# A causal convolution on Trainium2: the carry's matmul of each channel as one 64x64 tile of the array, outputs kept four groups at a time

## The chip, the cores and the metric

The kernel runs on all 8 cores of one Trainium2 chip (two dies of four cores). Every core runs the same program; nothing is exchanged between cores. The metric is the device time of the slowest core in microseconds, the median of several runs.

## What is computed

The reference has two blocks over a sequence of 8192 rows of 512 channels. The second is a feed-forward block with expert-mixed weights; the change does not touch it. The first is a state-space layer, cut here to what matters:

```python
x_in = x @ in_W.T + in_b
u = jnp.swapaxes(x_in, 1, 2)                      # channels by time
dtA = A * dt[:, None]                             # 512 channels x 32 complex states
K = jnp.exp(dtA[:, :, None] * jnp.arange(Lseq))
k = 2.0 * jnp.einsum('hn,hnl->hl', Ceff, K).real  # one filter per channel
y = irfft(rfft(u, n) * rfft(k, n), n)[..., :Lseq] # causal convolution, 8192 long
y = y + u * D_skip[:, None]
```

then a gelu, a gated linear unit and an output projection. Each core computes the convolution for the whole sequence and all 512 channels.

## The kernel before

The convolution is done in chunks: 8192 times are 64 chunks (CH) of 128 (P). For one channel the output of a chunk is a 128x128 Toeplitz matrix of the filter's first 128 taps, applied to the chunk, plus what the 32 complex states at the chunk's start still give, a product with a table of powers. Four channels (Q) make a group, 128 groups (G) the whole. `project_and_powers` makes the tables of powers (128 rows by 2 by 128 for each group, in DRAM), and the weights of the taps. `convolve`, from line 696 on, has these steps, in pairs of groups (PAIR, 64 pairs in all):

- `turn(n)` (L780): PE transposes the power tables of a pair. `copy_v` (L857): ACT copies them out of PSUM.
- `take_in(n)` (L795): 16 matmuls give the states that each chunk adds; `keep_x` (L867): ACT copies them to `states`.
- `make_taps(k)` (L809), every second pair: the filter taps of four groups, in the PSUM tile `kp`, two banks. `save_taps`: ACT copies them to `first_taps` in four pieces of four partitions (L883), adds the skip weight (L887) and writes them to DRAM (L895).
- The scan over the 64 chunks, on DVE (L968 to L975), for a batch of 32 groups at a time.
- `spread(n)` (L910): ACT copies the scanned states of a pair to `carry`, 8 copies of 32 partitions. Channel q of a group goes to 64 rows (real and imaginary part of 32 states) at `N * (q % 2 * 2)`, so channels 0 and 1 lie in rows 0 to 63 and 64 to 127 of one pair, 2 and 3 in the same rows of the other. The stationary operand has 128 columns: 64 for the chunks of the even channel and 64 for the odd; the blocks that mix the two are zero.
- `give_out(n)`: for each group and each of its two channel pairs, two matmuls of the taps with 64 output columns each (L828, 128 rows of contraction, output in PSUM partitions 0 to 63 or 64 to 127), then one matmul of the carry on the whole array (L833), accumulated over both. `yp` has three slots (YR) of one PSUM bank, a slot for each pair.
- `keep_y(n)` (L922): ACT copies a slot to `y_s` (two buffers), `save_y(n)` (L929) writes it to DRAM.

All matmuls here are f32; the trace shows two passes (two records) for each of them, one for a transpose.

What sets the order is the list `PHASES`, read by every engine:

```python
PHASES = [(0, None), (1, None), (2, 0), (3, 1), (None, 2), (None, 3)]
```

The first number is the batch of 32 groups (16 pairs) that is taken in, the second the batch that is given out. In this text the entries are phases 0 to 5: phases 0 and 1 only take in, 2 and 3 do both, 4 and 5 only give out. In a phase PE does, pair by pair, `give_out(n)`, `turn(n + 1)`, `make_taps`, `take_in(n)`; ACT does `keep_y(n)`, `spread(n + 2)`, `save_y(n)`, `copy_v(n + 1)`, `keep_x(n)` and a part of `save_taps`. SP loads, group by group, `pg_out` (powers, 128 KB, L756) and `taps` (the overlapping rows of the Toeplitz matrix, 256 KB, L759) into a ring of 5 slots (OR), and `pg_in` (128 KB, L746) into a ring of 8. `load_out(g)` waits until group g - 5 has been given out (`out_used`), and in phases 2 and 3 `load_in` stands behind it in the same queue.

PSUM has 8 banks: before, `vp` has 1, `xp` 2, `kp` 2 and `yp` 3. After the convolution all engines meet at a barrier; `glu_and_gate` (from line 994) starts by loading y from DRAM.

Of the kernel before, what the change touches and what calls it, by code (L numbers as in the profile page):

```python
# [21 lines left out]
P = 128  # L22
# [3 lines left out]
Q = P // N  # L26
# [30 lines left out]
def hold(eng, passed):  # L57

    eng.sem_inc(passed, 1)

# [13 lines left out]
def project_and_powers(nc, s, x_rev, in_WT, in_b, log_dt, C_re, C_im, log_A_real, A_imag, D_skip, u,  # L74
# [4 lines left out]
    with ExitStack() as ctx:  # L79
# [178 lines left out]
        def save(eng, groups, table, saved):  # L258

            for q in range(Q):  # L260
                for m in range(2):
                    rows = slice(N * (q % 2 * 2 + m), N * (q % 2 * 2 + m) + N)
                    eng.dma_start(powers_d[groups, rows, q // 2].rearrange("g n j -> n g j"),
                                  table[N * q:N * q + N, :, m]).then_inc(saved, 16)
# [6 lines left out]
        with nc.Block() as block:  # L271
# [41 lines left out]
            def _(dve):  # L313
# [197 lines left out]
                for q in range(Q):  # L511
                    for m, sign in enumerate((1.0, -1.0)):
                        to = N * (q % 2 * 2 + m)
# [182 lines left out]
def convolve(nc, s, u, scan_same, scan_cross, tap_weights, skip):  # L696
# [6 lines left out]
    with ExitStack() as ctx:  # L703
        sb, ps, sem = tensors(nc, s, ctx)
        XR, IR, OR, PAIR, CR, YR, YS = 2, 8, 5, 2, 2, 3, 2
# [6 lines left out]
        carry = sb("carry", [P, CR, 2, 2, CH, PAIR])  # L712
        y_s = sb("y_s", [P, YS, PAIR, 2, P])
# [5 lines left out]
        kp = ps("kp", [P, 2, QUADS, P])  # L719
        yp = ps("yp", [P, YR, PAIR, 2, P])  # L720
# [4 lines left out]
        cleared, carry_ready = sem("cleared"), sem("carry_ready")  # L725
# [13 lines left out]
        with nc.Block() as block:  # L739
# [30 lines left out]
            def _(pe):  # L770
# [12 lines left out]
                def take_in(n):  # L783
# [5 lines left out]
                    for j in range(PAIR):  # L789
                        for m in range(2):  # L790
                            at = (j * 2 + m) * CH
                            for q in range(Q):
                                rows = slice(N * q, N * q + N)
                                of = N * (q % 2 * 2 + m)
# [5 lines left out]
                def make_taps(k):  # L800
# [3 lines left out]
                    if k % QUADS == 0 and half >= 2:  # L804
                        pe.wait_ge(taps_copied, QUADS * (half - 1))
                    for pair in range(2):
                        for i in range(QUADS):
                            g = k * QUADS + i
                            last = nc.tensor.matmul(kp[N * i:N * i + Q, half % 2, k % QUADS], tap_weights[:, pair, g, :],  # L809
# [4 lines left out]
                def give_out(n):  # L814

                    if n >= YR:
                        pe.wait_ge(y_kept, n - YR + 1)
                    for j in range(PAIR):
                        g = n * PAIR + j
                        r = g % OR  # L820
                        pe.wait_ge(taps_loaded[r], 16 * (g // OR) + 16)
                        pe.wait_ge(pg_out_loaded[r], 16 * (g // OR) + 16)

                        for pair in range(2):

                            for h in range(2):
                                q = pair * 2 + h
                                nc.tensor.matmul(yp[CH * h:CH * h + CH, n % YR, j, pair], u[:, g * Q + q, :],  # L828
                                                 taps[:, r, q], start=True, stop=False, skip_group_check=True)

                            if j == 0 and pair == 0:
                                pe.wait_ge(carry_ready, n + 1)
                            last = nc.tensor.matmul(yp[:, n % YR, j, pair], carry[:, n % CR, pair].rearrange("p h c j -> p j (h c)")[:, j], pg_out[:, r, pair],  # L833
                                                    start=False, stop=True, skip_group_check=True)
# [16 lines left out]
            def _(act):  # L851
# [21 lines left out]
                def save_taps(half, part):  # L873
# [7 lines left out]
                    if part < QUADS:  # L881
                        rows = slice(N * part, N * part + Q)
# [1029 lines left out]
```

## Time and profile before

| | us |
|---|---|
| median of 3 runs (lowest, highest) | 1971.16 (1969.11, 2054.83) |
| the profiled execution, its own time | 1962.29 |
| its span, slowest core (core 1) | 1960.5 |
| spans of the eight cores | 1930.8 to 1960.5 |
| PE busy | 1625.9 (83% of the span) |
| DVE busy | 1244.3 (63%) |
| ACT busy | 896.6 (46%) |
| POOL busy | 528.2 (27%) |

How to read it: PE is TensorE's matmuls, PEld its weight loads, ACT is ScalarE, DVE VectorE, POOL GpSimd, SP SyncE (it only issues transfers). "Busy" is the time in which at least one instruction of the engine runs; matmuls on different tiles of the array overlap, so their number times their mean is more than the busy time. PEclk is TensorE's granted clock as a share of 2.4 GHz; it is either 1.2 or 2.4 at a moment. Times in the rows count from the start of the span of core 1. The convolution lies between 365 and 834 us.

### The profile page before, as it was taken

How to read it: one execution, taken by the hardware profiler on the slowest of the kernel's cores; microseconds unless marked ns; L12 is line 12 of the kernel's file. 1: busy time of each engine (PE TensorE's matmuls, PEld its weight loads, DVE VectorE, ACT ScalarE, POOL GpSimd, SP SyncE). 2: the span in 40 equal slices, each digit the busy share in tenths (PEclk: the TensorE clock that was granted, in tenths of full speed). 3: DMA queues.
4: the chain of work that ended last, by engine and by line, in shares of the span. 5: the costliest groups of instructions: out<-in, count | busy, mean ns of one | idle time of the engine just before them, and what ended most of it. 6: DMA issues, size and time to landing. Idle time of an engine off the chain costs nothing. (4 is left out here: it accounts for less than half of the span.)

```text
span 1960.5 us, 28826 instructions; the slowest of 8 cores (1930.8 to 1960.5 us)
## 1 busy us (share of the span) xinstructions
PE 1625.9 (83%) x9603; PEld 1229.6 (63%) x9603; DVE 1244.3 (63%) x3251; ACT 896.6 (46%) x1988; POOL 528.2 (27%) x669
## 2 busy tenths in 40 slices
PE   3997667566889999947999999999999995287887
PEld 3775545344555555536777777777777773166665
DVE  4887778279162620046667666677677763899985
ACT  5997667355766655442333333333333321132212
POOL 1323445300000000004433333334444441122213
PEclk9999777787887655568999999999999997588988
DMA  3222655566888887789755555555555411799991
GB/s 84 73 71 75 133 115 118 141 149 138 203 206 201 215 195 179 165 205 192 182 130 129 129 129 129 129 129 129 129 129 124 116 46 43 235 304 303 323 323 62
DMA packets 261843, 304.61 MB, mean 155 GB/s; under 512 B 18808, under 2 KB 179832, under 8 KB 261696
## 3 DMA queue, kind: packets, MB, share of 16 engines
q1 hardware_dynamic: 223472, 282.13, 56.7%
q10 hardware_dynamic: 37072, 18.28, 3.2%
q0 software_dynamic: 1152, 2.36, 0.5%
q8 instruction: 77, 1.26, 0.3%
q14 instruction: 70, 0.57, 0.1%
HBM read 266.53 MB, written 103.28 MB: 189 GB/s over the span
## 5 line engine op out<-in xcount | busy, mean ns | idle before, releaser
L1395 POOL TENSOR_TENSOR rstdc<-varc,minus_half 128x1 f32<-128x1 f32 x192 | 153.3, 799 | 885.5 <-DVE varc L1259 885.5
L69 PE MATMUL zp<-g_hi,gw_hi 128*128 128x512 f32 x512 | 208.3, 407 | 28.4 <-DVE gw_lo L1358 24.4
L69 PE MATMUL zp<-g_hi,gw_lo 128*128 128x512 f32 x512 | 204.1, 399 | 0.0
L69 PE MATMUL zp<-g_lo,gw_hi 128*128 128x512 f32 x512 | 204.1, 399 | 0.0
L833 PE MATMUL yp<-pg_out,carry 128*128 128x128 f32 x512 | 174.8, 436 | 29.2 <-ACT carry L910 29.2
L1739 DVE SCALAR_TENSOR_TENSOR mixed<-expert,gate,mixed 128x1024 f32<-128x1024 f32 x112 | 167.1, 1492 | 8.5 <-DMA expert<-tw_d 1.7
L833 PEld LDWEIGHTS yp<-pg_out,carry 128*128 128x128 f32 x512 | 109.8, 266 | 98.2 <-issue 67.3
L910 ACT ACTIVATE carry<-states 32x126 f32<-32x126 f32 x512 | 157.7, 308 | 24.2 <-DVE states L975 17.0
L1204 ACT ACTIVATE hp<-hp,gate_bias 128x512 f32<-128x512 f32 x64 | 42.4, 662 | 253.9 <-PE hp L69 253.9
L968 DVE TENSOR_TENSOR scan_a<-scan_same,states 128x64 f32<-128x64 f32 x248 | 55.7, 225 | 159.0 <-ACT states L867 150.6
L828 PE MATMUL yp<-taps,u 128*64 128x128 f32 x1024 | 152.9, 390 | 0.0
L1180 ACT ACTIVATE work<-zp,half_bias 128x512 f32<-128x512 f32 x64 | 43.9, 686 | 198.4 <-PE zp L69 198.4
L69 PEld LDWEIGHTS zp<-g_hi,gw_hi 128*128 128x128 f32 x512 | 97.8, 191 | 50.3 <-DVE gw_lo L1358 24.7
L286 PE MATMUL tp<-ident,xn 128*128 128x128 f32 x256 | 46.9, 312 | 89.4 <-ACT xn L607 89.0
L1325 DVE SCALAR_TENSOR_TENSOR work<-work 128x512 f32<-128x512 f32 x64 | 44.2, 691 | 111.4 <-ACT work L1182 111.4
L69 PEld LDWEIGHTS zp<-g_hi,gw_lo 128*128 128x128 f32 x512 | 97.5, 190 | 23.3
L69 PEld LDWEIGHTS zp<-g_lo,gw_hi 128*128 128x128 f32 x512 | 97.9, 191 | 21.4
L69 PE MATMUL up<-w_hi,xn_hi 128*128 128x512 f32 x256 | 109.6, 428 | 0.0
L69 PE MATMUL up<-w_lo,xn_hi 128*128 128x512 f32 x256 | 108.5, 424 | 0.0
L69 PE MATMUL up<-w_hi,xn_lo 128*128 128x512 f32 x256 | 107.6, 420 | 0.0
L69 PE MATMUL hp<-x_hi,gt_hi 128*128 128x512 f32 x256 | 101.9, 398 | 4.5 <-ACT hp L1204 3.1
L672 POOL TENSOR_TENSOR columns<-columns,minus_half 128x1 f32<-128x1 f32 x64 | 54.4, 850 | 188.5 <-DVE columns L341 188.1
(260 smaller groups left out, 4047.5 us busy)
## 6 DMA issues: line engine op xcount, KB each, us to landing
expert<-tw_d SPq DMA_DIRECT2D x128, 512.0 KB, 6.0
taps<-kernel_d SPq DMA_DIRECT2D x128, 256.0 KB, 5.5
tw_d<-in_TW1T SPq DMA_DIRECT2D x64, 512.0 KB, 11.3
tw_d<-in_TW2T SPq DMA_DIRECT2D x64, 512.0 KB, 12.9
x_t<-in_x_rev SPq DMA_DIRECT2D x64, 256.0 KB, 2.9
pg_in<-powers_d SPq DMA_DIRECT2D x128, 128.0 KB, 5.1
pg_out<-powers_d SPq DMA_DIRECT2D x128, 128.0 KB, 4.3
y_d<-y_s ACTq DMA_DIRECT2D x64, 256.0 KB, 5.0
```

What stands on the lines that cost most here:

```text
L69: done = nc.tensor.matmul(out_, a, b, start=(first and k == 0 and m == 0), stop=(last and k == pairs - 1 and m == 2))
L286: last = nc.tensor.transpose(tp[:, c % 2, k * P:(k + 1) * P], xn[:, c % 2, k * P:(k + 1) * P], ident[:, :])
L672: nc.gpsimd.tensor_tensor(rstd[:, i], var[:, i], minus_half[:, :], ALU.pow).then_inc(rstd_ready, 1)
L828: nc.tensor.matmul(yp[CH * h:CH * h + CH, n % YR, j, pair], u[:, g * Q + q, :], taps[:, r, q], start=True, stop=False, skip_group_check=True)
L833: last = nc.tensor.matmul(yp[:, n % YR, j, pair], carry[:, n % CR, pair].rearrange("p h c j -> p j (h c)")[:, j], pg_out[:, r, pair], star ...
L910: last = nc.scalar.activation(carry[to:to + N, n % CR, q // 2, q % 2, 1:CH], states[N * q:N * q + N, b % XR, 1:CH, m, g:g + PAIR], ACT.Copy)
L968: nc.vector.tensor_tensor(scan_a[:, :, :], same, S[:, c], ALU.mult).then_inc(scan_op, 1)
L1180: nc.scalar.activation(th[:, m % 2], zp[:, m % 2, 1], ACT.Tanh, bias=half_bias[:, o:o + 1], scale=0.5).then_inc(th_ready, 1)
L1204: nc.scalar.activation(hp[:, :], hp[:, :], ACT.Relu, bias=gate_bias[:, o:o + 1], scale=1.0, accum_out=gate_sum[:, o, b:b + 1]).then_inc(h_ ...
L1325: nc.vector.scalar_tensor_tensor(za[:, m % 2], th[:, m % 2], 1.0, za[:, m % 2], ALU.add, ALU.mult).then_inc(v_ready, 1)
L1395: nc.gpsimd.tensor_tensor(rstdc[:, which, i], varc[:, which, i], s.minus_half[:, :], ALU.pow).then_inc(root[which], 1)
L1739: nc.vector.scalar_tensor_tensor(mixed[:, p % 2], expert[:, a % RING], gate[:, e:e + 1], base_w[:, :] if e == 0 else mixed[:, p % 2], ALU. ...
```

## The change

A function gives the rows at which a channel's real (m = 0) or imaginary (m = 1) part stands. Channels 0 and 3 are now in rows 0 to 63, channels 1 and 2 in rows 64 to 127; all users of the layout call it (the tables in DRAM, the tap weights, `take_in`, `spread`, `give_out`). So the four channels of a group have four different tiles of 64x64: rows 0 or 64, output columns 0 (channels 0, 2) or 64 (channels 1, 3).

```diff
+def rows_of(q, m):
+    return N * ((q % 2 ^ q // 2) * 2 + m)
...
-        XR, IR, OR, PAIR, CR, YR, YS = 2, 8, 5, 2, 2, 3, 2
+        XR, IR, OR, PAIR, CR, YR, YS = 2, 8, 5, 2, 2, 2, 2
...
-        carry = sb("carry", [P, CR, 2, 2, CH, PAIR])
-        y_s = sb("y_s", [P, YS, PAIR, 2, P])
+        carry = sb("carry", [P, CR, 2, CH, PAIR])
+        y_s = sb("y_s", [P, YS, 2 * PAIR, 2, P])
...
-        kp = ps("kp", [P, 2, QUADS, P])
-        yp = ps("yp", [P, YR, PAIR, 2, P])
+        kp = ps("kp", [P, QUADS, P])
+        yp = ps("yp", [P, YR, 2, 2 * PAIR, P])
...
                 def make_taps(k):
                     half = k // QUADS
-                    if k % QUADS == 0 and half >= 2:
-                        pe.wait_ge(taps_copied, QUADS * (half - 1))
+                    if k == 0:
+                        pe.wait_ge(taps_cleared, 1)
+                        nc.tensor.matmul(kp[:, :, :], first_taps[:, 0], first_taps[:, :, :], start=True, stop=True,
+                                         skip_group_check=True)
+                    elif k % QUADS == 0:
+                        pe.wait_ge(taps_copied, half)
...
                 def give_out(n):
-                    if n >= YR:
-                        pe.wait_ge(y_kept, n - YR + 1)
+                    slot = n // 2 % YR
+                    if n % 2 == 0 and n // 2 >= YR:
+                        pe.wait_ge(y_kept, n // 2 - YR + 1)
                     for j in range(PAIR):
...
                         pe.wait_ge(taps_loaded[r], 16 * (g // OR) + 16)
-                        pe.wait_ge(pg_out_loaded[r], 16 * (g // OR) + 16)
                         for pair in range(2):
                             for h in range(2):
                                 q = pair * 2 + h
-                                nc.tensor.matmul(yp[CH * h:CH * h + CH, n % YR, j, pair], u[:, g * Q + q, :],
+                                nc.tensor.matmul(yp[CH * h:CH * h + CH, slot, pair, k], u[:, g * Q + q, :],
                                                  taps[:, r, q], start=True, stop=False, skip_group_check=True)
-                            if j == 0 and pair == 0:
-                                pe.wait_ge(carry_ready, n + 1)
-                            last = nc.tensor.matmul(yp[:, n % YR, j, pair], carry[:, n % CR, pair].rearrange("p h c j -> p j (h c)")[:, j], pg_out[:, r, pair],
-                                                    start=False, stop=True, skip_group_check=True)
+                        pe.wait_ge(pg_out_loaded[r], 16 * (g // OR) + 16)
+                        if j == 0:
+                            pe.wait_ge(carry_ready, n + 1)
+                        for pair in range(2):
+                            for h in range(2):
+                                of = rows_of(pair * 2 + h, 0)
+                                last = nc.tensor.matmul(yp[CH * h:CH * h + CH, slot, pair, k],
+                                                        carry[of:of + CH, n % CR, pair, :, j],
+                                                        pg_out[of:of + CH, r, pair], start=False, stop=True,
+                                                        skip_group_check=True, tile_position=(of, CH * h))
                         last.then_inc(out_used, 1)
...
-                    if part < QUADS:
-                        rows = slice(N * part, N * part + Q)
-                        nc.scalar.activation(first_taps[rows, :, 1:P], kp[rows, half % 2, :, 0:P - 1],
-                                             ACT.Copy).then_inc(taps_copied, 1)
-                    elif part == QUADS:
+                        nc.scalar.activation(first_taps[:, :, 1:P], kp[:, :, 0:P - 1], ACT.Copy).then_inc(taps_copied, 1)
+                    elif part == 1:
...
-                def keep_y(n):
-                    act.wait_ge(out_used, (n + 1) * PAIR)
+                def keep_y(k):
+                    act.wait_ge(out_used, (k + 1) * 2 * PAIR)
...
-                    nc.scalar.activation(y_s[:, n % YS], yp[:, n % YR], ACT.Copy).then_inc(y_kept, 1)
+                    for pair in range(2):
+                        last = nc.scalar.activation(y_s[:, k % YS, :, pair], yp[:, k % YR, pair], ACT.Copy)
+                    last.then_inc(y_kept, 1)
...
                             n = b_out * PAIRS + i
-                            keep_y(n)
+                            if n % 2:
+                                keep_y(n // 2)
                             if i + CR < PAIRS:
                                 spread(n + CR)
-                            save_y(n)
+                            if n % 2:
+                                save_y(n // 2)
...
-                        half, part = divmod(done, PAIRS // 2)
+                        half, part = divmod(done + 1, PAIRS // 2)
```

`yp` has now two slots of two banks, a slot for four groups: channels 0 and 1 in one bank, 2 and 3 in the other. `kp` has one bank, set to zero once by a matmul with zeros (L811), so that one ACT copy over all partitions can take it; `save_taps` starts one pair earlier. In the listings below (and in the changed file) the taps' matmul is L835, the carry's L844, the tap weights' L818, `copy_v` L870, `keep_x` L880, `spread` L920, `keep_y` L933, `save_y` L941.

PE, at the start of phase 2, the first pair given out. Before:

```order
L828 MATMUL yp<-taps,u 64x128 x2
L833 MATMUL yp<-pg_out,carry 128x128
L828 MATMUL yp<-taps,u 64x128 x2
L833 MATMUL yp<-pg_out,carry 128x128
L828 MATMUL yp<-taps,u 64x128 x2
L833 MATMUL yp<-pg_out,carry 128x128
L828 MATMUL yp<-taps,u 64x128 x2
L833 MATMUL yp<-pg_out,carry 128x128
L780 MATMUL vp<-ident,pg_in 128x128 x4
```

The same place after:

```order
L835 MATMUL yp<-taps,u 64x128 x4
L844 MATMUL yp<-pg_out,carry 64x128 x4
L835 MATMUL yp<-taps,u 64x128 x4
L844 MATMUL yp<-pg_out,carry 64x128 x4
L785 MATMUL vp<-ident,pg_in 128x128 x4
```

A group is now four matmuls of the taps and then four of the carry, instead of two and one, twice.

ACT, in the middle of the phases that only give out (4 and 5), two pairs. Before:

```order
L922 ACTIVATE y_s<-yp 128x512
L910 ACTIVATE carry<-states 32x126 x8
L929 DMA y_d<-y_s 128x4x128
L922 ACTIVATE y_s<-yp 128x512
L910 ACTIVATE carry<-states 32x126 x8
L929 DMA y_d<-y_s 128x4x128
```

After:

```order
L920 ACTIVATE carry<-states 32x126 x8
L933 ACTIVATE y_s<-yp 128x4x128 x2
L920 ACTIVATE carry<-states 32x126 x8
L941 DMA y_d<-y_s 128x8x128
L920 ACTIVATE carry<-states 32x126 x8
```

The same copies, two of y together after every second pair, and one transfer of 512 KB in place of two of 256 KB.

PE, the first taps of phase 0, after; the row of L811 is new:

```order
L785 MATMUL vp<-ident,pg_in 128x128 x8
L811 MATMUL kp<-first_taps 128x512
L818 MATMUL kp<-pg_in,tap_weights 4x128 x8
L800 MATMUL xp<-u,v 32x64 x16
L785 MATMUL vp<-ident,pg_in 128x128 x4
```

The rest of PE's order in phases 0 and 1 stands as before, and so does the order of SP's transfers.

## Rows read from the trace of the kernel before

**Rows 1.** The page: busy tenths of 40 slices of 49 us, clock and DMA.

```profile
PE   3997667566889999947999999999999995287887
...
PEclk9999777787887655568999999999999997588988
DMA  3222655566888887789755555555555411799991
```

**Rows 2.** Windows of phases 2, 3, 4, 5: us, busy time of each engine, clock, DMA.

```profile
451.60:548.90 97.30, 81.58 (x1026) 54.92 (x1026) 42.26 (x235) 64.65 (x188) 0.00 (x0) 0.83 0.86 196
548.90:651.70 102.80, 91.51 (x1150) 60.95 (x1146) 44.67 (x248) 69.72 (x205) 0.00 (x0) 0.83 0.89 210
651.70:740.70 89.00, 85.72 (x388) 50.66 (x384) 44.67 (x248) 51.31 (x151) 0.00 (x0) 0.53 0.84 192
740.70:830.60 89.90, 86.80 (x385) 51.16 (x384) 0.00 (x0) 48.82 (x144) 0.00 (x0) 0.50 0.76 173
```

**Rows 3.** Timeline of PE at clock 0.50, phase 5: start us, us, engine, operation.

```profile
750.66 0.70 PE L828 MATMUL yp<-taps,u 128*64 128x128 f32 x4
...
751.29 0.80 PE L833 MATMUL yp<-pg_out,carry 128*128 128x128 f32 x2
...
752.01 0.70 PE L828 MATMUL yp<-taps,u 128*64 128x128 f32 x4
```

**Rows 4.** Timeline of PE at clock 1.00, phase 2.

```profile
485.69 0.44 PE L828 MATMUL yp<-taps,u 128*64 128x128 f32 x4
486.06 0.50 PE L833 MATMUL yp<-pg_out,carry 128*128 128x128 f32 x2
486.49 0.44 PE L828 MATMUL yp<-taps,u 128*64 128x128 f32 x4
```

**Rows 5.** Timeline at clock 0.50: four tiles of the array, 4 and 32 columns each.

```profile
520.90 1.04 PE L809 MATMUL kp<-pg_in,tap_weights 128*4 128x128 f32 x16
...
521.71 1.08 PE L795 MATMUL xp<-u,v 128*32 128x64 f32 x32
...
522.72 0.30 PEld L828 LDWEIGHTS yp<-taps,u 128*64 128x64 f32 x4 [0.17 <-issue]
```

**Rows 6.** Waits between 450 and 650 us: total, times, longest.

```profile
PE vp L780 <- DMA pg_in<-powers_d: 23.6, 14, 3.6
```

**Rows 7.** Waits between 650 and 835 us.

```profile
PE yp L833 <- ACT carry L910: 6.4, 2, 3.3
```

**Rows 8.** Timeline of ACT in phase 5.

```profile
765.65 0.60 ACT L922 ACTIVATE y_s<-yp 128x512 f32<-128x512 f32 x1 [2.25 <-PE yp L833]
...
767.56 1.26 ACT L910 ACTIVATE carry<-states 32x126 f32<-32x126 f32 x4
771.07 0.60 ACT L922 ACTIVATE y_s<-yp 128x512 f32<-128x512 f32 x1 [2.25 <-PE yp L833]
```

**Rows 9.** Windows of 10 us in phases 2 and 3 with a full DMA share.

```profile
500.00:510.00 10.00, 6.76 (x90) 4.51 (x92) 0.00 (x0) 6.09 (x18) 0.00 (x0) 1.00 1.00 223
...
614.00:624.00 10.00, 9.25 (x136) 6.21 (x136) 0.00 (x0) 7.34 (x23) 0.00 (x0) 1.00 0.99 227
...
638.00:648.00 10.00, 9.92 (x182) 6.88 (x172) 0.00 (x0) 7.81 (x24) 0.00 (x0) 1.00 1.04 302
```

**Rows 10.** DMA issues, 460 to 650 us: count, KB, median us to landing.

```profile
taps<-kernel_d SPq DMA_DIRECT2D x61, 256.0 KB, 7.3
...
y_d<-y_s ACTq DMA_DIRECT2D x30, 256.0 KB, 7.7
```

**Rows 11.** DMA issues, 660 to 740 us.

```profile
taps<-kernel_d SPq DMA_DIRECT2D x30, 256.0 KB, 4.5
```

**Rows 12.** First carry of phase 2, timeline.

```profile
451.57 0.80 PE L833 MATMUL yp<-pg_out,carry 128*128 128x128 f32 x2 [19.52 <-ACT carry L910]
```

**Rows 13.** The copy of the taps: ns min/median/max, first and last start.

```profile
L883 ACT ACTIVATE first_taps<-kp x32: 566/584/587, 386.4 to 679.1; 4x508 f32<-4x508 f32 x32
```

**Rows 14.** Timeline of the start of the scan and of the end of the convolution.

```profile
400.08 0.23 DVE L968 TENSOR_TENSOR scan_a<-scan_same,states 128x64 f32<-128x64 f32 x1 [44.47 <-ACT states L867]
...
831.24 0.37 ACTq L929 DMA_DIRECT2D y_d<-y_s  x1
834.02 1.74 SPq L1062 DMA_DIRECT2D y_t<-y_d  x4
```

More of the change, by code:

```diff
@@ L261, in save @@
                 for m in range(2):
-                    rows = slice(N * (q % 2 * 2 + m), N * (q % 2 * 2 + m) + N)
+                    rows = slice(rows_of(q, m), rows_of(q, m) + N)
                     eng.dma_start(powers_d[groups, rows, q // 2].rearrange("g n j -> n g j"),
@@ L808, in make_taps @@
                             g = k * QUADS + i
-                            last = nc.tensor.matmul(kp[N * i:N * i + Q, half % 2, k % QUADS], tap_weights[:, pair, g, :],
+                            last = nc.tensor.matmul(kp[N * i:N * i + Q, k % QUADS], tap_weights[:, pair, g, :],
                                                     pg_in[:, g % IR, pair], start=(pair == 0), stop=(pair == 1),
@@ L880, in save_taps @@
                             act.wait_ge(taps_saved, 16 * QUADS * half)
-                    if part < QUADS:
-                        rows = slice(N * part, N * part + Q)
-                        nc.scalar.activation(first_taps[rows, :, 1:P], kp[rows, half % 2, :, 0:P - 1],
-                                             ACT.Copy).then_inc(taps_copied, 1)
-                    elif part == QUADS:
-                        act.wait_ge(taps_copied, QUADS * (half + 1))
+                        nc.scalar.activation(first_taps[:, :, 1:P], kp[:, :, 0:P - 1], ACT.Copy).then_inc(taps_copied, 1)
+                    elif part == 1:
+                        act.wait_ge(taps_copied, half + 1)
                         nc.scalar.activation(first_taps[:, :, 0:1], skip[:, half * QUADS:(half + 1) * QUADS].unsqueeze(2),
                                              ACT.Copy).then_inc(taps_skipped, 1)
-                    elif part == QUADS + 1:
+                    elif part == 2:
                         act.wait_ge(taps_skipped, half + 1)
@@ L953, in _ @@
                         done += 1
-                last = NBATCH * PAIRS - 1
+                last = NBATCH * PAIRS // 2 - 1
                 for i in range(YS):
@@ L983, in _ @@
             def _(pool):
-                nc.gpsimd.memset(first_taps[:, :, :], 0.0)
+                nc.gpsimd.memset(first_taps[:, :, :], 0.0).then_inc(taps_cleared, 1)
                 nc.gpsimd.memset(states[:, :, 0], 0.0)
-                nc.gpsimd.memset(carry[:, :, :, :, :, :], 0.0)
+                nc.gpsimd.memset(carry[:, :, :, :, :], 0.0)
                 nc.gpsimd.memset(zeros, 0.0).then_inc(cleared, 1)
```

30 lines of the change are left out of this document (15 added, 15 removed).

## The prediction

> **What bounds the kernel now.** I read the page's slices first [rows 1]: in the 15th to the 17th (686 to 833 us) PE stands at 9 tenths or more and its granted clock at 5: always busy, at 1.2 GHz. Then I cut the convolution by its phases [rows 2]. Phases 4 and 5 take 89.0 and 89.9 us for 16 pairs each, with PE busy for 86 us of each at clock 0.50, ACT for 51 and 49, DMA at a share of 0.84 and 0.76. The 3.3 us that PE stands twice are the start of each of the two phases, where the first carry isn't spread yet [rows 7]. Between those starts a pair takes 5.42 us (771.07 - 765.65), and ACT is done with its part 3.17 us after it began [rows 8]: PE alone sets the pace. Phases 2 and 3 take 97.3 and 102.8 us, about 6.1 us for a pair. PE is busy for 0.84 and 0.89 of them, at a mean clock of 0.83, and waits 23.6 us for `pg_in` [rows 6]; the DMA share is 0.86 and 0.89. There two things bind by turns.
>
> **The group on PE, worked out.** At clock 0.50 the four records of two tap matmuls take 0.63 us until the carry starts, the carry's two records 0.72 us until the next taps [rows 3]. Each holds a change of the array's tiling. A group is that twice: 2 x 1.35 = 2.70 us, a pair 5.4, as rows 8 say. At clock 1.00 it is 0.37 and 0.43 us, a group 1.60 [rows 4]. What a pass of 128 moving columns costs without a change of tiling I take from the tap weights: 16 records on four column tiles, so four passes, last 0.81 us, 0.20 each (0.10 at the other clock) [rows 5].
>
> After the change the taps of a group are four passes in one go: 0.63 + 2 x 0.20 = 1.03 us. The carry is eight records on four tiles of 64x64. No row shows tiles that differ in rows. Its lower bound is two passes that all four tiles share, like the taps' four records: 0.63 us. Its upper bound is eight passes one by one, each as dear as a pass of the carry now, its weight load uncovered: 8 x 0.36 = 2.9 us. I take 0.63, as the nearest rows are two tiles of 64 columns and four of 4 and of 32, and those start together [rows 3, 5]. The group is then 1.66 us at clock 0.50 and 0.37 + 2 x 0.10 + 0.37 = 0.94 us at clock 1.00. PE's floor for a pair is 3.3 us in phases 4 and 5.
>
> **What is late next, phases 4 and 5.** ACT needs 3.17 us for a pair [rows 8]; the copies of y are as many as before and as large (two of 512 columns for two pairs), only later. DMA moves 1024 KB = 1.05 MB for a pair (2 x (128 + 256) in, 256 out), 193 GB/s at today's pace. Its ceiling: where the share was full in phases 2 and 3, it delivered 223, 227 and 302 GB/s in 10 us [rows 9], which is 4.7 to 3.5 us for a pair. I take 240, nearer to the two rows that are alike: 4.35 us. The ring of five slots allows it: at 2.2 us a group five groups are 11 us, and a slot needs 1.7 us on PE, some 0.8 to issue and 4.5 to 7.3 to land [rows 10, 11]. So DMA, not PE, is last, and 30 pairs (all but the first of each phase) save 5.42 - 4.35 = 1.07 us: **-32 us**. If PE's clock rose there, it would give nothing more.
>
> **Phases 2 and 3.** The same group saves 1.04 us at clock 0.50 and 0.66 at 1.00; 1.5 us for a pair at the mixed clock of 0.83. But a pair moves 1.31 MB here, and at the same 240 GB/s that is 5.5 us against 6.1. The bounds are 5.9 (223 GB/s) and about 5.0 (ACT is busy for 4.0 to 4.4 us a pair and has waits on PE inside [rows 2]). I take 5.65: 32 x 0.45 = **-14 us**.
>
> **Phases 0 and 1.** The matmul that clears `kp` has 512 columns, so two passes of four times 0.20: +1.6 us at clock 0.50, and PE is what the first pairs wait for. `kp` has one bank, so four times PE waits in `make_taps` until ACT has copied the last taps (0.58 us [rows 13]), with `copy_v`, `take_in` and the loads of `pg_in` behind it: between 0 and 1 us each, I take 0.4. Together **+3 us**. It isn't hidden: the scan of batch 0 starts when `keep_x` has its last pair (400.08), and the first carry of phase 2 waits for it for 19.5 us [rows 12, 14]. That the taps are saved earlier gives nothing for the same reason, and three copies fewer on ACT fall where ACT isn't last.
>
> **Starts and end.** At the starts of phases 3, 4 and 5 `keep_y` copies twice before `spread`, +0.6 us; but PE has then done all taps of the first group, -0.6. At the end of phase 5 there is one copy more (+0.6), and a transfer of 512 KB in place of 256 KB, which took 2.8 us from issue to the next stage's first load [rows 14]; 256 KB more at 240 GB/s are 1.1 us. **+1.5 us**. The y buffers don't bind: issue to landing is up to 7.7 us [rows 10], a buffer comes round every 17 us. The later stages stand as they are.
>
> **Sum.** -32 - 14 + 3 + 1.5 = -41 us. Against the profiled execution (1962.3) that is 1921. The median of the runs shown stands 9 us above it, so a run should read 1971 - 41 = **1930 us**, -2.1%. A measurement of this kernel tells about 2% (39 us) from no change, so the forecast lies on that bound.
>
> **A rule that speaks against it.** The two channels in rows 0 and 64 with the same bank (0 and 1, then 2 and 3) write one PSUM bank from two row tiles, in different partitions. The Trainium skill, "TensorEngine Tiling (Array Packing)", Gotcha 1: PSUM Pressure, says that different row tiles cannot access the same PSUM bank simultaneously; by it the carry goes in two rounds, which is the second rival below. The trace has no row tiles to test it. A second rule, in "TensorE: Matmul & The Clock Gate", Part 3, is that a weight load passes a running matmul only when its row group differs. By it channels 0 and 3 would wait for each other; the taps of two channels have all rows in common and yet their four records take 0.63 us where two records on the whole array take 0.72 [rows 3], so the measurement stands against the rule, and I give it nothing.
>
> **The rivals.**
> 1. *DMA takes the gain.* A full share yields 223 GB/s and not 240, as it did twice in 10 us [rows 9]: 4.7 us a pair in phases 4 and 5 (-21), 5.9 in 2 and 3 (-6): 1971 - 27 + 4.5 = **1949 us**. For it: a DMA share of 0.86 and 0.89 already where PE isn't bound. Against: 302 GB/s at 638 us.
> 2. *The carry in two rounds.* +0.40 us a group at clock 0.50. Phases 4 and 5 have PE at 4.1 us, just under DMA: I give 4.6 us a pair for the two together (-25); in 2 and 3 half of the gain stays (-7): **1944 us**. For it: the shared bank. Against: the partitions differ.
> 3. *DMA goes along.* At 302 GB/s a pair of phases 4 and 5 is 3.5 us (-57), in 2 and 3 it is 5.0 (-32): 1971 - 89 + 4.5 = **1887 us**. For it: landing takes 4.5 us where PE paces the loads and 7.3 where it doesn't [rows 10, 11], so there is a reserve. Against: two of three full windows.
> 4. *Slower: tiles with different rows don't overlap.* The eight passes go one after another: 0.63 - 0.40 + 8 x 0.20 = 1.83 us, a group 2.86 and a pair 5.7 in phases 4 and 5 (+10), +3 in 2 and 3: 1971 + 13 + 4.5 = **1989 us**; with every weight load uncovered (2.9 us) a group is 3.9, and it ends near 2080. It decides from a carry of 1.67 us a group on (2.70 - 1.03). For it: no row shows such tiles. Against: tiles that differ in columns overlap in all three forms of rows 3 and 5.
>
> **How the numbers follow.** Chances: forecast 0.41, rival 1 0.23, rival 2 0.11, rival 3 0.14, rival 4 0.08, something unseen 0.03. The range of 8 in 10 goes from rival 3 to some 40 us above the forecast, 1886 to 1972. Faster by over 2% (under 1932) are rival 3 and somewhat more than half of the forecast, with a little of the others: 0.42. Slower by over 2% (over 2010) is the dear end of rival 4 and the unseen: 0.06. Within 2%: 0.52.
>
> **What would show it.** Right: at clock 0.50 the carry's eight records start within two passes and the next taps 0.6 to 0.7 us after the first; PE waits for `taps` or `pg_out` in phases 4 and 5, which it never does now; a DMA share above 0.92 there and a phase of 70 to 75 us. Rival 1: share near 1 and 78 us. Rival 2: channels 1 and 3 a pass late. Rival 3: 60 us and less. Rival 4: 92 us or more. Phases 0 and 1 are wrong if the first carry of phase 2 isn't 2 to 4 us later than 451.6. The whole is wrong if the time goes or comes after the convolution's end, where nothing was changed.

## The result

| | us | ratio to the kernel before [95% interval] |
|---|---|---|
| kernel before, median of 4 runs (lowest to highest) | 1970.1 (1967.6 to 2054.8) | |
| kernel after, median of 4 runs | 1950.7 (1944.3 to 1951.3) | 0.9896 [0.9876, 0.9916] |
| forecast | 1930 (1886 to 1972) | |

The run of 2054.8 us was disturbed, and the ratios leave such runs out. The change brings 1.0%, half of what was forecast. The two profiled executions differ by 12 us (1962.3 and 1950.3). A count of the stretches, each the mean over the eight cores, shows where (us; "first turn" is PE's first transpose of the convolution, the tail runs from the last carry to the first load of y):

| | first turn to scan | phase 2 | phase 3 | phase 4 | phase 5 | tail |
|---|---|---|---|---|---|---|
| before | 31.2 | 100.6 | 96.7 | 89.5 | 89.4 | 3.9 |
| after | 32.3 | 99.4 | 96.1 | 82.6 | 81.7 | 5.4 |
| forecast of the change | +3 | -14 for both | | -32 for both | | +1.5 |
| measured | +1.1 | -1.8 for both | | -14.6 for both | | +1.5 |

Together -13.8, the 12 us of the profiled executions within their scatter. The other 6 us of the medians aren't placed: before's median lay between 1961 and 1976 in the comparisons below. So the ratios, each to the before of its own comparison, carry the argument better than medians of different comparisons do. In one phase single cores of before lie up to 7 us apart, and the windows below, of one core each, differ from the means by as much.

The page of after, as [rows 1]: in the 14th to the 17th slice (633 to 828 us) PE has fallen to 4 to 6 tenths, and DMA stands at 8 and 9.

```profile
PE   3997676574777666478999999999999984377787
...
PEclk9999667797778655588999999999999996598889
DMA  3223655565989889888444445444444402799991
```

Windows of core 0, the slowest of after, phases 2 to 5 (columns as in [rows 2]):

```profile
454.70:550.00 95.30, 69.81 (x1164) 45.87 (x1164) 42.24 (x235) 60.08 (x182) 0.00 (x0) 0.77 0.86 200
550.00:648.00 98.00, 70.48 (x1216) 46.69 (x1216) 44.66 (x248) 65.01 (x196) 0.00 (x0) 0.79 0.92 216
648.00:730.00 82.00, 52.51 (x560) 31.55 (x554) 44.68 (x248) 49.04 (x148) 0.00 (x0) 0.59 0.85 201
730.00:809.00 79.00, 52.99 (x508) 31.64 (x502) 0.00 (x0) 47.91 (x144) 0.00 (x0) 0.54 0.92 208
```

PE's work in phase 5 fell from 86.8 to 53.0 us. The phase fell by 8, since DMA went up only from 173 to 208 GB/s. In phases 2 and 3 PE has 12 and 21 us less to do, and the DMA rate is what it was (196 and 210, now 200 and 216).

The group on PE, timelines as [rows 3] and [rows 4]. First at clock 0.50, phase 5:

```profile
765.95 1.12 PE L835 MATMUL yp<-taps,u 128*64 128x128 f32 x8 [2.45 <-DMA taps<-kernel_d]
767.00 0.71 PE L844 MATMUL yp<-pg_out,carry 64*64 64x128 f32 x8
767.64 1.12 PE L835 MATMUL yp<-taps,u 128*64 128x128 f32 x8
768.69 0.71 PE L844 MATMUL yp<-pg_out,carry 64*64 64x128 f32 x8
```

Then at clock 1.00, phase 2:

```profile
461.25 0.66 PE L835 MATMUL yp<-taps,u 128*64 128x128 f32 x8
461.83 0.45 PE L844 MATMUL yp<-pg_out,carry 64*64 64x128 f32 x8
462.22 0.65 PE L785 MATMUL vp<-ident,pg_in 128*128 128x128 f32 x4
```

From carry to carry a group is 768.69 - 767.00 = 1.69 us: 1.05 for the taps, 0.64 for the eight records of the carry. At full clock it is 462.22 - 461.25 = 0.97. The weight loads of the carry, engine PEld, and the length of one record (second row: ns min/median/max), between 766 and 770 us:

```profile
767.00 0.31 PEld L844 LDWEIGHTS yp<-pg_out,carry 64*64 64x64 f32 x8 [0.33 <-issue]
```
```profile
L844 PEld LDWEIGHTS yp<-pg_out,carry x16: 178/200/222, 767.0 to 768.8; 64*64 64x64 f32 x16
L844 PE MATMUL yp<-pg_out,carry x16: 417/445/473, 767.0 to 769.0; 64*64 64x128 f32 x16
```

Eight passes in turn would be 8 x 0.20 = 1.6 us, by the price of a pass in the prediction. They take 0.64, and the trace has the records of the first pass of all four tiles start between 767.005 and 767.025, those of the second between 767.273 and 767.293: all four tiles run at the same time. Eight loads of 200 ns take 0.31 us, so they too lie beside each other, tiles with the same rows included. The four loads of the second pass start from 767.067 on, while the records of the first four matmuls still run (each 472 ns).

The waits of after, 650 to 810 us and then 450 to 650 us (engine, line, what ended the wait: total us, times, longest), where [rows 7] and [rows 6] had only the phase starts and 23.6 us:

```profile
PE yp L835 <- DMA taps<-kernel_d: 48.0, 42, 3.1
...
PE yp L844 <- ACT carry L920: 7.5, 2, 4.4
```
```profile
PE vp L785 <- DMA pg_in<-powers_d: 47.3, 28, 4.4
...
PE yp L844 <- ACT carry L920: 21.9, 2, 19.3
```

And why `taps` is late: DMA issues, 460 to 650 us, then 660 to 725 us (median from issue to landing, as [rows 10] and [rows 11]).

```profile
taps<-kernel_d SPq DMA_DIRECT2D x62, 256.0 KB, 8.5
y_d<-y_s ACTq DMA_DIRECT2D x16, 512.0 KB, 11.1
```
```profile
taps<-kernel_d SPq DMA_DIRECT2D x26, 256.0 KB, 10.1
y_d<-y_s ACTq DMA_DIRECT2D x7, 512.0 KB, 11.8
```

In phase 4 the same 256 KB took 4.5 us before. A slot of the ring now needs 1.7 us on PE, some 0.8 to issue and 10.1 to land, 12.6 us in all. Five groups at the forecast pace of 2.2 us are 11 us, at the measured pace 5 x 82.6/32 = 12.9 us. So with these landings five slots don't cover the pace that was forecast, and only just cover the one that came.

The end of the convolution, timeline of all engines: the copy of four groups and its transfer stand between the last carry and the loads of the next stage (before: 831.24 to 834.02 in [rows 14]).

```profile
809.34 0.45 PE L844 MATMUL yp<-pg_out,carry 64*64 64x128 f32 x8
809.86 1.09 ACT L933 ACTIVATE y_s<-yp 128x512 f32<-128x512 f32 x2 [5.07 <-PE yp L844]
810.97 0.37 ACTq L941 DMA_DIRECT2D y_d<-y_s  x1
814.65 1.75 SPq L1076 DMA_DIRECT2D y_t<-y_d  x4
```

### The profile page after: what moved, and what is told of

Read it like the earlier page. It is cut to its first block and busy times, and to the rows that moved or that the text cites. A ratio compares the mean times of both kernels' runs of the same rounds, so it can differ in the third digit from the quotient of the medians.

```text
span 1948.3 us, 29732 instructions; the slowest of 8 cores (1924.3 to 1948.3 us)
## 1 busy us (share of the span) xinstructions
PE 1538.8 (79%) x10117; PEld 1175.4 (60%) x10117; DVE 1243.8 (64%) x3251; ACT 881.9 (45%) x1964; POOL 525.5 (27%) x669
## 3 DMA queue, kind: packets, MB, share of 16 engines
q1 hardware_dynamic: 223472, 282.13, 55.3%
## 5 line engine op out<-in xcount | busy, mean ns | idle before, releaser
L920 ACT ACTIVATE carry<-states 32x126 f32<-32x126 f32 x512 | 157.5, 308 | 68.8 <-PE yp L844 43.5
L835 PE MATMUL yp<-taps,u 128*64 128x128 f32 x1024 | 122.2, 379 | 48.2 <-DMA taps<-kernel_d 48.0
L835 PEld LDWEIGHTS yp<-taps,u 128*64 128x64 f32 x1024 | 78.9, 188 | 82.5 <-DMA taps<-kernel_d 50.9
L785 PE MATMUL vp<-ident,pg_in 128*128 128x128 f32 x256 | 54.5, 320 | 76.1 <-DMA pg_in<-powers_d 68.5
```

What stands on the lines that cost most here:

```text
L785: last = nc.tensor.transpose(vp[:, j, m], pg_in[:, g % IR, m], s.ident[:, :])
L835: nc.tensor.matmul(yp[CH * h:CH * h + CH, slot, pair, k], u[:, g * Q + q, :], taps[:, r, q], start=True, stop=False, skip_group_check=True)
L920: last = nc.scalar.activation(carry[to:to + N, n % CR, q // 2, 1:CH], states[N * q:N * q + N, b % XR, 1:CH, m, g:g + PAIR], ACT.Copy)
```

## Is it the bytes?

After this the theory was that DMA is the bound, at some 205 GB/s where I had counted on 240. Whether bytes, packets, place or the number of slots in flight set that rate was open. Four kernels test it. "Phases" with four numbers gives phases 2 to 5 as means over the cores.

**half_taps** loads two of a group's four tap matrices and uses them for all four channels (the values of the other two are left out):

```diff
-sp.dma_start(taps[:, g % OR], bass.AP(rows.tensor, rows.offset, [[1, P], [2 * P, Q], [1, P]])
+sp.dma_start(taps[:, g % OR, 0:2], bass.AP(rows.tensor, rows.offset, [[1, P], [2 * P, 2], [1, P]])
...
-                                                 taps[:, r, q], start=True, stop=False, skip_group_check=True)
+                                                 taps[:, r, q % 2], start=True, stop=False, skip_group_check=True)
```

> The changed kernel, but only two of a group's four tap matrices are loaded (128 KB instead of 256) and used for all four channels. In the changed kernel's phases 4 and 5 (about 82 us each, 5.1 us a pair) PE waits for taps. Theory 'DMA rate' (the engines deliver some 205 GB/s of this mix): a pair moves 0.79 MB instead of 1.05, 3.9 us a pair, a phase of about 64 us; phases 2 and 3 together 27 us shorter; in all about 60 us less than the changed kernel, 1890. Theory 'something else holds the loop' (ACT, waits between PE and ACT): phases stay within 5 us of 82 and the time within 15 us of 1950.

Measured: 1921.9 us, 0.979 [0.974, 0.984], between the two. Phases 90.1, 89.1, 74.8, 73.7. Its windows of phases 4 and 5:

```profile
642.20:717.00 74.80, 50.82 (x514) 30.29 (x513) 44.64 (x248) 48.48 (x148) 0.00 (x0) 0.58 0.82 162
717.00:788.70 71.70, 52.28 (x508) 31.57 (x512) 0.00 (x0) 47.40 (x143) 0.00 (x0) 0.54 0.91 171
```

A quarter of the bytes of a group is gone (128 of 512 KB), and the rate falls from 201 and 208 to 162 and 171 GB/s at the same share of busy time. So a fixed number of bytes a second isn't the bound. Packets a second aren't either. The load queue q1 in phase 4 (packets, MB, share of the 16 engines), first after in 65 us, then half_taps in 66 us:

```profile
q1 hardware_dynamic: 17209, 10.07, 68.4%
```
```profile
q1 hardware_dynamic: 11765, 7.41, 66.9%
```

A packet of this queue took 0.684 x 16 x 65 / 17209 = 0.041 us on an engine in after, and 0.060 us in half_taps.

**taps_512_apart** and **taps_2kb_apart** load as many bytes from other places: packets of 512 B, each at an address of its own, or of 2 KB. The taps' values are left out.

```diff
-rows = s.kernel[g * Q:(g + 1) * Q, 0:P]
-sp.dma_start(taps[:, g % OR], bass.AP(rows.tensor, rows.offset, [[1, P], [2 * P, Q], [1, P]])
+rows = s.powers[(g + 64) % (G - 4)]
+sp.dma_start(taps[:, g % OR], bass.AP(rows.tensor, rows.offset, [[2 * P, P], [2 * P * P, Q], [1, P]])
```

The other one ends in `[[Q * P, P], [1, Q * P]]`.

> The changed kernel, with the taps' tiles filled from the tables of powers: the same 512 packets of 512 bytes a group, but every packet from an address of its own (the Toeplitz read takes its 512 packets from one stretch of 4 KB). The taps' values are left out. Theory 'packets of 512 bytes are what costs' : phases 4 and 5 stay at 80 to 84 us, the share of DMA at about 0.9, 1950 in all. Theory 'reads that overlap in one stretch of DRAM are slow': packets of q1 get shorter, landing falls from 10 us to about 6, phases 4 and 5 fall below 72 us, in all 1920 or less.

> The changed kernel, with each partition's four tap rows filled by one packet of 2 KB from an address of its own (128 packets a group instead of 512, same bytes; the taps' values are left out). Theory 'packets of 512 bytes are what costs': the late stages move 300 GB/s with packets of 2 and 4 KB, so phases 4 and 5 fall to about 60 us each (then ACT with 3.2 us and PE with 3.4 us a pair are last), 2 and 3 to about 85 each, in all about 1880 to 1895. Theory 'the ring of five slots is too shallow': landing stays near 10 us and the phases within 6 us of 82. Theory 'memory shared by eight cores' : little is gained too, as bytes are the same.

Measured: 1873.8 us, 0.954 [0.949, 0.960], phases 77.2, 78.6, 59.9, 59.1; and 1857.7 us, 0.946 [0.941, 0.950], phases 73.6, 76.7, 57.3, 55.3. Windows of phases 4 and 5 of the first, and the landing of its taps there:

```profile
616.10:678.60 62.50, 42.92 (x516) 26.16 (x512) 44.65 (x248) 48.27 (x147) 0.00 (x0) 0.78 0.98 268
678.60:740.00 61.40, 44.99 (x516) 27.34 (x512) 0.00 (x0) 48.02 (x144) 0.00 (x0) 0.72 0.97 259
```
```profile
taps<-powers_d SPq DMA_DIRECT2D x29, 256.0 KB, 6.3
```

Same count and size of packets, same bytes, same ring: 268 GB/s in place of 201, and 77 us less (some 70 by the ratios). Larger packets add only 16 us to that. What differs is where the read finds its data: the 512 packets of the Toeplitz read all lie in 4 KB of DRAM, four rows of 255 taps, each packet 4 bytes beside the one before. A part of the gain may come through PE: its mean granted clock in phases 4 and 5 was 0.78 and 0.72 here and 0.59 and 0.54 in after, and it was busy for 42.9 and 45.0 us in place of 52.5 and 53.0 with the same work. The runs don't part the two.

**y_pairs_or6** keeps and writes y by pairs again, in the same two-bank slots, and has room for a sixth slot of the ring with that (computes everything):

```diff
-XR, IR, OR, PAIR, CR, YR, YS = 2, 8, 5, 2, 2, 2, 2
+XR, IR, OR, PAIR, CR, YR, YS = 2, 8, 6, 2, 2, 2, 2
...
-y_s = sb("y_s", [P, YS, 2 * PAIR, 2, P])
+y_s = sb("y_s", [P, YS, PAIR, 2, P])
...
-                    slot = n // 2 % YR
+                    slot = n % YR
```

> The changed kernel with the tile of 64x64 kept, but y kept and written by pairs as before (a slot of yp is two half-used banks, two copies of 256 columns a pair, writes of 256 KB), and the room that this frees in SBUF used for a sixth slot of pg_out and taps. Theory 'DMA rate': the loads only wait longer in the queue (landing 12 us instead of 10), phases 4 and 5 stay at 80 to 84 us, the time within 6 us of the changed kernel's 1950. Theory 'ring too shallow': a fifth more in flight, phases 4 and 5 at about 70 us, 1925 or less.

Measured: 1927.6 us, 0.981 [0.977, 0.984]; phases 92.5, 92.4, 78.7, 79.8. Better than after. Which of its two edits does it was left to **y_pairs**, the same with five slots:

> As y_pairs_or6 (which took 1927.6, ratio 0.981), but with the ring of five slots. If the sixth slot made the gain: 1945 to 1951, phases 2 to 5 as in the changed kernel (99, 96, 83, 82 us). If writing y by pairs made it (bursts of 256 KB in place of 512 KB, the last write smaller): 1930 or less. The landing of taps should be near 9 us at 5 slots in both.

Measured: 1951.1 us, 0.990 [0.987, 0.993], phases 99.8, 95.9, 81.3, 81.6. That is after's time, and the interval doesn't touch that of six slots. The sixth slot is the gain, some 18 us by the ratios (0.990 and 0.981; 23 by the medians). Waits of y_pairs between 640 and 808 us, then of y_pairs_or6 between 634 and 795 us:

```profile
ACT y_s L933 <- DMA y_d<-y_s: 56.7, 17, 6.0
...
PE yp L835 <- DMA taps<-kernel_d: 24.3, 21, 2.8
```
```profile
ACT y_s L933 <- DMA y_d<-y_s: 54.1, 22, 4.9
...
PE yp L835 <- DMA taps<-kernel_d: 8.6, 6, 2.2
```

With six slots PE hardly waits for `taps` any more. But writing y by pairs brought a wait that after doesn't have: the two y buffers now hold one pair each, and ACT stands for 54 us until one is written out.

## What about the place is slow?

**taps_shifted** is taps_512_apart with each packet starting p floats further, as the Toeplitz read's do (`[[2 * P + 1, P], [2 * P * P, Q], [1, P]]`). **taps_same_row** lets all 128 partitions read the same four rows from their start (`[[0, P], [2 * P, Q], [1, P]]`). Both leave the taps' values out.

> The changed kernel, the taps' tiles filled by 512 packets of 512 bytes, each from a stretch of its own, but partition p starts p floats off the even address, as the Toeplitz read does (the taps' values are left out). taps_512_apart, with even starts, took 59.5 us for a phase 4 or 5. Theory 'one stretch of DRAM is read 512 times': this is like taps_512_apart, 58 to 62 us a phase, about 1875. Theory 'packets that start off an even address are slow': it is like the changed kernel, 78 to 84 us a phase, about 1945.

> The changed kernel, every partition reading the same four rows from their even starts (four rows of 512 bytes, each 128 times; the shift by one float is left out). Theory 'one stretch of DRAM is read 512 times': phases 4 and 5 at 80 us or more, about 1945 or above. Theory 'packets that start off an even address are slow': 58 to 62 us a phase, about 1875.

Measured: 1880.3 us, 0.954 [0.949, 0.960], phases 79.1, 82.0, 63.3, 61.1; and 1992.0 us, 1.011 [1.006, 1.016], phases 110.7, 103.7, 91.0, 86.5. Windows of phases 4 and 5 of the second:

```profile
666.20:760.50 94.30, 51.72 (x522) 31.02 (x515) 44.67 (x248) 50.47 (x153) 0.00 (x0) 0.58 0.86 178
760.50:847.20 86.70, 55.41 (x512) 33.04 (x512) 0.00 (x0) 45.94 (x140) 0.00 (x0) 0.52 0.90 183
```

Packets that start off their natural boundary cost little: 6 us by the medians, nothing by the ratios (0.954 both), 11 us by the sums of the phases. Aligned packets from one place are slower than the real read. So it is the narrow place, not the alignment.

The packets in the trace say the same. In phase 4 only `taps` has packets of 512 bytes in the load queue. What one of them took on its DMA engine, mean over the cores (over 100 ns: how many of them, and their part of the packets' time):

| | mean ns | over 100 ns |
|---|---|---|
| before_apart (below) | 29 | 0.9%, 8% |
| taps_512_apart | 31 | 1.2%, 12% |
| taps_shifted | 33 | 2.0%, 19% |
| after | 41 | 3.6%, 36% |
| taps_same_row | 46 | 4.6%, 42% |
| half_taps (two rows, 2 KB) | 66 | 10%, 62% |

The median is 27 ns in all of them, and a packet of 512 bytes that writes y takes 27 to 29 ns on average on every core of these runs. So a few packets, and only those of the narrow read, are very slow. All reads with a mean of 41 ns and more come from `kernel_d`, those of 33 and less from `powers_d`; no run reads `kernel_d` with each packet from a place of its own.

**before_apart** is the kernel before with the loads of taps_512_apart. It tells what the tile is worth when the loads are fast.

> The kernel before, with the taps' tiles filled from even addresses apart (the taps' values are left out), so the carry is one matmul on the whole array and the loads are fast. Theory 'PE bounds phases 4 and 5 of before, DMA those of after': phases 4 and 5 stay at 89 us each, 2 and 3 (PE busy for 0.84 and 0.89 of them) fall to 88 to 92, in all about 1950; then the tile is worth some 75 us where loads are fast. Theory 'the slow reads already held phases 4 and 5 of before': they fall below 80 us.

Measured: 1944.7 us, 0.984 [0.971, 0.997]. Its windows of phases 2 to 5:

```profile
450.40:528.70 78.30, 74.96 (x1084) 51.46 (x1084) 42.32 (x236) 65.51 (x191) 0.00 (x0) 0.96 0.91 253
528.70:609.30 80.60, 75.25 (x1094) 51.20 (x1086) 44.70 (x248) 68.88 (x202) 0.00 (x0) 0.96 0.94 261
609.30:698.30 89.00, 85.71 (x389) 50.66 (x385) 44.67 (x248) 51.53 (x151) 0.00 (x0) 0.53 0.71 192
698.30:787.70 89.40, 86.31 (x384) 50.99 (x384) 0.00 (x0) 49.06 (x144) 0.00 (x0) 0.50 0.62 173
```

Phases 4 and 5 don't move (89.2 and 89.4, as [rows 2]): there PE was the bound and hid the slow read. Phases 2 and 3 fall to 80 and 82: there the read held the kernel already. The clock has a part in this fall. PE's granted clock there rose from 0.83 to 0.96, its busy time for the same work fell from 81.6 and 91.5 us to 75.0 and 75.3, and it is now busy for 0.96 and 0.93 of the two phases. With fast loads the change is worth some 60 us by the ratios (0.984 to 0.954, the first one uncertain by 0.013) and 71 by the medians; with the real ones it takes 20.

**kp_alone** is the kernel before with only the edits of `make_taps` and `save_taps`: one bank, its clearing matmul, one copy.

> The kernel before with the part on the taps alone: kp in one bank, cleared by the matmul with zeros, one copy on ACT instead of four, PE's wait for it. The forecast gave it +3 us, all ahead of the scan. Theory of the forecast: from the first turn to the scan 34 us instead of 31.2, ratio 1.001 to 1.002. Rival, from the changed kernel's trace (32.3 us from the first turn to the scan): +1 us or less, the ratio not told from 1.000. Rival that it frees ACT where ACT binds: phases 2 and 3 shorter by 2 us or more.

Measured over 5 rounds: 1963.3 against 1961.3 us, ratio 1.000 [0.999, 1.002]; first turn to scan 32.2 us, 1.0 more than before.

## Another layout of the taps?

**pad_4kb** puts the filters' rows 4 KB apart in DRAM in place of 1 KB. **copies2_pad** has the six slots of y_pairs_or6 and two such tables 2 MB apart, and the halves of the partitions read different ones. Both compute everything.

```diff
-sp.dma_start(taps[:, g % OR], bass.AP(rows.tensor, rows.offset, [[1, P], [2 * P, Q], [1, P]])
+sp.dma_start(taps[:, g % OR], bass.AP(rows.tensor, rows.offset, [[1, P], [8 * P, Q], [1, P]])
...
-    s.kernel = scratch("kernel_d", (D, 2 * P))
+    s.kernel = scratch("kernel_d", (D, 8 * P))
```

> The changed kernel with one edit: a channel's row of taps in DRAM has a pitch of 4 KB instead of 1 KB, so the four rows of a group's Toeplitz read lie in four stretches and not in one. Correct values, same transfers. Theory 'it is the 4 KB stretch (or what serves it) that is read too often': a quarter of the reads for each, phases 4 and 5 between 60 and 72 us, 2 and 3 between 78 and 90, in all 1885 to 1925. Theory 'it is the row of 512 to 1024 bytes': each row is still read 128 times, phases as in the changed kernel (99, 96, 83, 82), 1945 to 1955.

> y_pairs_or6 (1927.6, phases 92.5, 92.4, 78.7, 79.8 us) with the taps' rows at a pitch of 4 KB and written to DRAM twice; partitions 0 to 63 read the first copy, 64 to 127 the second, in two transfers of 128 KB. Correct values. Each row is read 64 times instead of 128. Theory 'it is the row': half of the way to the reads apart, phases 4 and 5 at 65 to 72 us, in all 1890 to 1910. Theory 'it is the stretch of 4 KB': eight stretches for one, phases 4 and 5 near 60, in all 1870 to 1885. SP issues one transfer more a group (0.44 us), which stays under 2 us a group.

Measured: 2393.5 us, 1.218 [1.214, 1.222], phases 215.6, 208.9, 183.2, 161.0; and 2372.5 us, 1.209 [1.206, 1.212]. No theory had this. Windows of phases 4 and 5 of pad_4kb, and the landing of its taps in phase 4:

```profile
888.30:1084.70 196.40, 55.82 (x514) 32.85 (x515) 44.67 (x248) 51.47 (x157) 0.00 (x0) 0.51 0.81 86
1084.70:1253.80 169.10, 55.78 (x512) 33.03 (x512) 0.00 (x0) 44.05 (x134) 0.00 (x0) 0.50 0.76 96
```
```profile
taps<-kernel_d SPq DMA_DIRECT2D x29, 256.0 KB, 23.6
```

The same packets and bytes at 86 GB/s in place of 201. The distance of 4 KB is bad in itself, and two copies 2 MB apart don't mend it. The Trainium skill, "DMA: Bandwidth & Descriptors", section "Latency and other measured facts", lists row pitches at large powers of two that cost a copy up to half of its rate, and calls the aliasing of memory channels an inference for it, not verified. The trace here agrees in kind, already at 4 KB (86 against 201 GB/s), though here the pitch lies between four rows that every partition reads, and not from partition to partition. A packet of the taps took 107 ns on average in pad_4kb in place of 41; 26% of them took over 100 ns, and these hold 80% of the time.

**rows_far** takes the lesson the other way: y_pairs_or6, with a group's four rows 129 KB apart and neighbouring groups 1 KB apart. It computes everything.

```diff
-rows = s.kernel[g * Q:(g + 1) * Q, 0:P]
-sp.dma_start(taps[:, g % OR], bass.AP(rows.tensor, rows.offset, [[1, P], [2 * P, Q], [1, P]])
+rows = s.kernel[g:g + 1, 0:P]
+sp.dma_start(taps[:, g % OR], bass.AP(rows.tensor, rows.offset, [[1, P], [(G + 1) * 2 * P, Q], [1, P]])
...
-    s.kernel = scratch("kernel_d", (D, 2 * P))
+    s.kernel = scratch("kernel_d", (Q * (G + 1), 2 * P))
```

> y_pairs_or6 (1927.6, ratio 0.981, phases 92.5, 92.4, 78.7, 79.8 us) with the taps' rows of a group's four channels 129 KB apart in DRAM instead of 1 KB; neighbouring groups 1 KB apart. Correct values, same transfers. At a pitch of 4 KB the phases took 216, 209, 183, 161 us, so the place of the rows matters, and a multiple of 4 KB is bad. Theory 'one stretch, or what serves it, is shared by all reads of a group': four places far apart give phases of 60 to 72 us for 4 and 5, 1880 to 1910 in all. Theory 'a row read by 128 partitions is slow wherever it lies': as y_pairs_or6, ratio 0.977 to 0.985.

Measured: 1913.2 us, 0.973 [0.966, 0.980]; phases 83.0, 83.7, 72.9, 73.1. Windows of phases 4 and 5, and two waits between 633 and 780 us:

```profile
633.40:704.10 70.70, 48.43 (x519) 29.49 (x514) 44.64 (x248) 50.40 (x163) 0.00 (x0) 0.64 0.98 229
704.10:779.30 75.20, 47.59 (x516) 29.07 (x512) 0.00 (x0) 49.78 (x160) 0.00 (x0) 0.66 0.91 214
```
```profile
ACT y_s L933 <- DMA y_d<-y_s: 36.8, 19, 3.8
PE yp L844 <- ACT carry L920: 35.4, 22, 6.8
```

This is the fastest version that computes everything, 1.7% under after by the ratios (54 us under the kernel before, of the same comparison). Its time falls between the two expectations. Against six slots alone the ratios differ by 0.008, some 15 us, and their intervals touch. The phases (78.7 to 72.9, 92.5 to 83.0) say more, but the profiled execution of y_pairs_or6 was its slowest, 11 us over its median. So the place of the rows is likely a part of the cause, and not the whole: the rate in phase 4 over the eight cores rose from 210 to 223 GB/s, and a packet of the taps took 39 ns in place of 42. Rows far apart leave the packets about as slow as they were, which points at the row itself, which all 128 partitions read. In this version ACT waits 36.8 us for a y buffer to be written out (54.1 in y_pairs_or6), and PE for the carry that ACT copies behind that: the next thing in the way is the two buffers of y, at one pair each.

## Why the forecast was half right

- **The group on PE.** Forecast 1.66 us at clock 0.50 and 0.94 at 1.00, measured 1.69 and 0.97. Rival 4 (tiles with different rows one after another) is out: they overlap.
- **Rival 2**, the carry in two rounds because two row tiles share a bank: out, eight records in 0.71 us. Different from what the Trainium skill, "TensorEngine Tiling (Array Packing)", Gotcha 1, says of row tiles and one bank, these two, which write different partitions, run together. The rule on weight loads of the same rows (the Trainium skill, "TensorE: Matmul & The Clock Gate", Part 3) doesn't hold here either: the eight loads lie beside each other within 0.31 us, the second four while the first four matmuls run. Neither had a part in the sum, and neither had to.
- **DMA is late next.** Right, and PE's 48.0 us of waits for `taps` in phases 4 and 5 show it. before_apart shows the other side: PE hid the read there before.
- **The steps that missed: "I take 240", and "the ring of five slots allows it".** With that rate I forecast a pair of 4.35 us in phases 4 and 5; they gave 201 and 208 GB/s and 5.1 us for each of 16 pairs, and -14.6 us in place of -32. For phases 2 and 3 the same number stood for 5.65 us a pair; the rate was 200 and 216, and they gave -1.8 in place of -14. The signs I had named for my own forecast, a share above 0.92 and a phase of 70 to 75 us, didn't come. The rate had two parts. A full share would have been about as good as I thought (201/0.85 = 236, 208/0.92 = 226, an estimate), but the share doesn't fill: I had let a load land in 4.5 to 7.3 us, and under the new pace it lands in 10.1, longer than five slots cover at the pace I forecast. y_pairs against y_pairs_or6 shows that, some 18 us. The other and larger part is the read itself, whose 512 packets come out of 4 KB: in its place 512 others gave 268 GB/s, and some 70 us.
- **I read [rows 9] as a ceiling of all transfers alike.** Those windows mix `taps` with reads that aren't slow. The rows that could have warned are in [rows 2]: phase 3 had a share of 0.89 and 210 GB/s, with PE waiting 23.6 us for `pg_in` in phases 2 and 3 [rows 6]. That said that a faster PE had little to gain there.
- **Rival 1** has the right time (1949) and size for phases 4 and 5 (-21 against -14.6), but not its sign: I had asked for a share near 1, and it was 0.85 to 0.92. That its time fits is in part luck: its terms give -22.5 us, the phases gave -13.8, and the 6 us that aren't placed make up most of the rest. Rival 3 is out for the real read; taps_2kb_apart shows that the pairs would take its 3.5 us if the read were another (55.3/16). Its -32 for phases 2 and 3 was mis-added, too: 32 pairs from 6.1 to 5.0 us are -35.
- **Phases 0 and 1**, +3: mis-sized. It measured +1.1 in after and +1.0 in kp_alone, with the ratio 1.000. The pieces came as priced: the two passes of L811 run from 372.5 to 374.5 us, and PE waits for the copy of the taps for 1.7 us in all. But only 1 us of this reaches the scan; what takes up the rest isn't shown. The sign, a first carry 2 to 4 us after 451.6, came on core 0 (451.8 to 454.7) and not on core 1 (451.6 to 450.8); the mean of the eight cores went from 444.6 to 444.9.
- **Starts and end**, +1.5: the tail went from 3.9 to 5.4 us, as forecast.

Open is what in the memory serves a narrow read slowly. Rows at 4 KB fall on the same addresses modulo 4 KB, rows at 1 KB or 129 KB spread over four of them, which would fit memory interleaved below 4 KB; no run tested that alone, and it doesn't tell 129 KB from 1 KB. In all runs eight cores read at once; whether the narrow read is slow for one core alone isn't known. Also not tried: six slots with the taps read once and spread inside the core, and more y buffers on top of rows_far.

## What to carry to other kernels

Before an engine is made faster, read the stage in which it already isn't alone the bound. What the DMA delivered there (196 to 210 GB/s) is what the faster engine got here (200 to 216). Then count the ring again with the landing time that the new pace brings, not with that of the old one. A load that many partitions make from the same few KB is dear for its bytes, and the pitch of its rows is worth a try: with six slots 1 KB gave 1927.6 us and 129 KB 1913.2; 4 KB gave 2393.5 with five. When the ring grows, look at the next buffer: here it was that of y.

## Not expected of the hardware

- The place of a read changed the rate of the whole core: 512 packets of 512 B gave 201 GB/s from within 4 KB, 178 from the same four pieces of 512 B, 268 each from its own KB, and 86 with four rows 4 KB apart.
- Leaving out a quarter of the bytes lowered the rate by a fifth (201 to 162 GB/s) at the same busy share of 0.82 to 0.85. A packet of the load queue took 60 ns in place of 41. So the share counts an engine as busy while its packets are merely slow, and doesn't tell alone how much more could be moved.
- The median packet of 512 B took 27 ns wherever it was read. A few long packets make the difference: 1.2% over 100 ns with each packet from its own KB, 3.6% from within 4 KB, 26% with the rows 4 KB apart.
- Four tiles of 64x64, two of them on the same rows and two with different rows on one PSUM bank, ran at the same time: the records of one pass start within 0.02 us, and two f32 passes of all four took 0.64 us at clock 0.50.
